# Two attention layers over a graph: value rows weighed four chunks at a time, transposed one-hots from broadcast lane rows, row ends written into place

## What was changed

- The four chunks of a group are weighed by one VectorE instruction instead of four, ahead of the four adds that used to alternate with them. TensorE and GpSimd wait for the group.
- The ordering stage also stores the lanes of the edges as a row in DRAM. In the attention layers SyncE loads 512 of them at a time, broadcast over the partitions, and ScalarE makes the transposed one-hots from them in two instructions. The bf16 copy, its transposes on TensorE and the copy back are gone.
- The ends of the rows are transposed straight into the places of the PSUM tiles `back` and `ahead`, which the scans read, instead of being copied by VectorE.
- ScalarE copies the carries, instead of VectorE. The carry product takes a row of the one-hots as its weights instead of a row made by VectorE, and the difference of maxima is min(gap, 0).

```diff
@@ -640,6 +646,11 @@
                                  bass.AP(tensor=k.keys.tensor, offset=0, ap=[[P, SB], [SB * P, NS], [1, P + 2]]))\
                         .then_inc(s_key_rows, 16)
 
+                sp.wait_ge(s_lane_h, 2)
+                sp.dma_start(k.lane_rows_a[0:NC * P].rearrange("(q p e) -> p q e", q=CQ, e=P), lane_h[:, :, :])\
+                    .then_inc(s_lane_out, 16)
+                sp.dma_start(k.lane_rows_a[NC * P:].rearrange("(o e) -> o e", o=1), no_lane[:, :]).then_inc(s_lane_out, 16)
+                sp.wait_ge(s_lane_out, 32)
                 sp.wait_ge(s_lowest, 1)
                 with nc.allow_non_contiguous_dma(reason="a few hundred numbers"):
                     sp.dma_start(k.lowest.rearrange("n s b -> b n s"), lowest[0:SB, :, :]).then_inc(s_lowest_out, 16)
...
@@ -691,6 +702,8 @@
                 step(nc.vector.tensor_scalar(own[:, :, :], lane_f[:, :, :], float(P), None, ALU.is_lt))
                 nc.vector.scalar_tensor_tensor(keys[:, :, :], dst_f[:, :, :], 1.0, own[:, :, :], ALU.add,
                                                ALU.mult).then_inc(s_keyed, 1)
+                nc.vector.memset(no_lane[:, :], -1.0).then_inc(s_lane_h, 1)
+                nc.vector.tensor_copy(lane_h[:, :, :], lane_f[:, :, :]).then_inc(s_lane_h, 1)
                 dve.wait_ge(s_src, 16 * CQ)
                 nc.vector.tensor_copy(src_f[:, :, :], src_rows[:, :, :]).then_inc(s_ready, 1)
                 dve.wait_ge(s_rec_b, 16)
...
@@ -1012,7 +1025,7 @@
 
         idx = new("idx", [P, RING, G], I32)
         gathered = new("gathered", [P, RING, G, width], F32)
-        is_lane_b = new("is_lane_b", [P, 2, G, P], BF16)
+        lane_row = new("lane_row", [P, 2, G * P], BF16)
         is_lane = sb("is_lane", [P, RING, G, P])
         values = sb("values", [P, 2, G, sum_w])
...
         passes = sb("passes", [1, H, SB + 1])
         passes_back = sb("passes_back", [1, H, SB + 1])
         carries = sb("carries_row", [1, 2, H, SB])
-        new_top = sb("new_top", [1, H])
+        gap = sb("gap", [1, H])
         less = sb("less", [1, H])
-        on_lane = sb("on_lane", [1, P])
         carried = sb("carried", [P, 2 + H])
         factor = sb("factor", [P, H])
-        ps_turn = tmp.enter_context(nc.psum_tensor(f"{name}_ps_turn", [P, 2, G, P], BF16))
+        ps_ends = tmp.enter_context(nc.psum_tensor(f"{name}_ps_ends", [1, 2, H, SB + 1], F32))
         ps_rows = tmp.enter_context(nc.psum_tensor(f"{name}_ps_rows", [P, 2, G, D if dots else P], F32))
         ps_scan = tmp.enter_context(nc.psum_tensor(f"{name}_ps_scan", [P, 512], F32))
         ps_sums = tmp.enter_context(nc.psum_tensor(f"{name}_ps_sums", [P, BANKS, 512], F32))
-        ps_x, ps_ends = ps_scan[:, 0:P], ps_scan[0:1, P:3 * P]
+        ps_x, ahead, back = ps_scan[:, 0:P], ps_ends[:, 0, :, :], ps_ends[:, 1, :, :]
         ps_carried = ps_scan[:, 3 * P:3 * P + 2 + H]
         ps_max, ps_largest = ps_scan[:, 0:P], ps_scan[:, P:2 * P]
-        s_idx, s_go, s_lane, s_turned, s_cols, s_rows = (sem(n) for n in ("idx", "go", "lane", "turned", "cols", "rows"))
+        s_idx, s_go, s_sp_go, s_lane, s_near, s_cols, s_rows = (
+            sem(n) for n in ("idx", "go", "sp_go", "lane", "near", "cols", "rows"))
+        s_row = [sem(f"row{n}") for n in range(2)]
+        s_passed, s_carries = sem("passed"), sem("carries")
         s_landed = [sem(f"landed{n}") for n in range(RING)]
         s_passes, s_flags, s_dst_sum, s_abs = (sem(n) for n in ("passes", "flags", "dst_sum", "abs"))
-        s_lane_b, s_prod, s_score, s_stage, s_x, s_local, s_ends = (
-            sem(n) for n in ("lane_b", "prod", "score", "stage", "x", "local", "ends"))
+        s_prod, s_score, s_stage, s_x, s_local, s_ends = (
+            sem(n) for n in ("prod", "score", "stage", "x", "local", "ends"))
         s_chain, s_carry, s_max, s_turned_back, s_less, s_weight, s_factor = (
             sem(n) for n in ("chain", "carry", "max", "turned_back", "less", "weight", "factor"))
         s_step, s_start, s_values, s_extra, s_sums, s_added, s_scaled = (
...
@@ -1079,13 +1091,25 @@
             return (s_landed[c], 16 * G * (a + 1)) if c >= 0 else (s_landed[c + RING], 16 * G * a)
 
         with nc.Block() as block:
+            @block.sync
+            def _(sp):
+                def groups(i, first):
+                    for u in range(2):
+                        g = 2 * i + u
+                        if not first:
+                            sp.wait_ge(s_near, g - 1)
+                            sp.sem_inc(s_sp_go, 1)
+                        sp.dma_start(lane_row[:, u, :], k.lane_rows_a[at(g * G * P, G * P)].partition_broadcast(P))\
+                            .then_inc(s_row[u], 16)
+                rounds(sp, NS * SG // 2, groups)
+
             @block.gpsimd
             def _(pool):
                 def groups(i, first):
                     for c in range(RING):
                         g = RING * i + c
                         if not first:
-                            pool.wait_ge(s_values, G * (g - RING + 1))
+                            pool.wait_ge(s_values, g - RING + 1)
                         pool.wait_ge(s_idx, g + 1)
                         pool.sem_inc(s_go, 1)
                         for j in range(G):
...
@@ -1108,19 +1132,19 @@
                                                    bias=k.lane_a[:, at(g * G + j, 1)], scale=-1.0)
                     ins.then_inc(s_abs, 1)
                     act.wait_ge(s_abs, g + 1)
-                    if n >= 2:
-                        act.wait_ge(s_turned, g - 1)
-                    nc.scalar.activation(is_lane_b[:, c % 2, :, :], is_lane[:, c, :, :], ACT.Relu, bias=1.0,
-                                         scale=-1.0).then_inc(s_lane_b, 1)
-                    act.wait_ge(s_lane_b, g + 1)
                     nc.scalar.activation(is_lane[:, c, :, :], is_lane[:, c, :, :], ACT.Relu, bias=1.0,
                                          scale=-1.0).then_inc(s_lane, 1)
 
-                def columns(g, u, n):
-                    act.wait_ge(s_turned, g + 1)
+                def turned_lanes(g, u, loaded, n):
+
+                    act.wait_ge(s_row[u], 16 * loaded)
                     if n >= 2:
                         act.wait_ge(s_rows, g - 1)
-                    nc.scalar.copy(lane_is[:, u, :, :], ps_turn[:, u, :, :]).then_inc(s_cols, 1)
+                    lanes_of = lane_is[:, u, :, :].rearrange("p j e -> p (j e)")
+                    nc.scalar.activation(lanes_of, lane_row[:, u, :], ACT.Abs, bias=k.own_lane[:, 0:1],
+                                         scale=-1.0).then_inc(s_near, 1)
+                    act.wait_ge(s_near, g + 1)
+                    nc.scalar.activation(lanes_of, lanes_of, ACT.Relu, bias=1.0, scale=-1.0).then_inc(s_cols, 1)
 
                 def come_in(a, v, first, last, between):
                     for q in range(SG):
...
@@ -1129,7 +1153,7 @@
                         if q == 0:
                             between(0)
                         if not (last and q == SG - 1):
-                            columns(g + 1, (c + 1) % 2, n + 1)
+                            turned_lanes(g + 1, (c + 1) % 2, SG * a + (c + 1) // 2 + 1, n + 1)
                         if n >= SG:
                             act.wait_ge(*landed(a, c - SG))
                         name_rows(g + SG, (c + SG) % RING)
...
@@ -1157,6 +1181,11 @@
                         nc.scalar.copy(passes[:, :, :], k.passes_on[:, at(s, 1), :].to_broadcast([1, H, SB + 1]))
                         nc.scalar.copy(passes_back[:, :, :], k.passes_back[:, at(s, 1), :].to_broadcast([1, H, SB + 1]))                            .then_inc(s_passes, 1)
                     if q == 1:
+                        act.wait_ge(s_passed, s + 1)
+                        if not (first and v == 0):
+                            act.wait_ge(s_carry, s)
+                        nc.scalar.copy(carries[:, 1, :, :], pass_back[:, :, 1:])
+                        nc.scalar.copy(carries[:, 0, :, :], pass_on[:, :, 0:SB]).then_inc(s_carries, 1)
                         act.wait_ge(s_less, 2 * s + 1)
                         if not (first and v == 0):
                             act.wait_ge(s_scaled, s)
...
-                columns(0, 0, 0)
+                turned_lanes(0, 0, 1, 0)
                 periods(act, come_in, work_out)
 
             @block.tensor
             def _(pe):
-                def turn(g, u, n):
-
-                    pe.wait_ge(s_lane_b, g + 1)
-                    if n >= 1:
-                        pe.wait_ge(s_cols, g)
-                    for j in range(G):
-                        ins = nc.tensor.transpose(ps_turn[:, u, j, :], is_lane_b[:, u, j, :], k.ident_b[:, :])
-                    ins.then_inc(s_turned, 1)
-
                 def rows(g, u, n, j, tiles):
...
@@ -1243,14 +1259,13 @@
                 def nothing(*chunk):
                     pass
 
-                def work_out(a, v, q, first, turn_next=nothing, row_of_next=nothing):
```

(83 more changed lines are left out.)

## The computation

```python
h = jnp.maximum(_layernorm(x, axis=-1), 0.0)
# second layer
sim = jnp.einsum('hed,hed->eh', q[:, c], k[:, r]) * scale     # r, c = src, dst
m = jax.ops.segment_max(sim, c, num_segments=bs)
p = jnp.exp(sim - m[c])
attn = p / jax.ops.segment_sum(p, c, num_segments=bs)[c]
agg = jax.ops.segment_sum(attn.T[..., None] * v[r], c, num_segments=bs)
x = x + agg @ Wo.T + bo
# third layer
logits = jax.nn.leaky_relu(a_src[src] + a_dst[dst], 0.2)
ex = jnp.exp(logits - jax.ops.segment_max(logits, dst, num_segments=n)[dst])
alpha = ex / jax.ops.segment_sum(ex, dst, num_segments=n)[dst]
out = jax.ops.segment_sum(xl[src] * alpha[:, :, None], dst, num_segments=n).reshape(n, H * C) + bias
```

## Baseline

| | before |
|---|---|
| median time of three runs, us | 4637.5 |
| the profiled execution's own time, us | 4640.09 |
| span of its profile, us | 4638.4 |
| VectorE busy, of the whole span | 2899.0 us (62%) |
| TensorE busy, of the whole span | 2690.6 us (58%) |
| gathers of the second layer | start 1577.1 to 2410.9 us |
| gathers of the third layer | start 2613.6 to 3269.5 us |
| 1600 to 2400 us: TensorE, VectorE, ScalarE, GpSimd busy, us | 552.62, 673.57, 382.05, 406.11 |
| 2650 to 3280 us: the same | 439.26, 509.56, 390.84, 409.65 |
| granted TensorE clock in these two | 0.83, 0.73 of full speed |
| mean ns in 1600 to 2400 us of L1398, L1399, L1403, L1404, L1406, L1408 | 274, 268, 258, 237, 336, 160 |

### Profiler output for the unedited kernel

The page is one execution under the profiler, slowest core; times in us unless marked ns, Lnnn a source line. Parts: engine busy times, 40 slices in busy tenths (PEclk is TensorE's granted clock), DMA queues, the critical chain, the costliest instruction groups (busy, mean ns, idle before and its releaser), DMA issues. The chain is left out here.

```text
span 4638.4 us, 64129 instructions
## 1 busy us (share of the span) xinstructions
PE 2690.6 (58%) x9990; PEld 1656.6 (36%) x9991; DVE 2899.0 (62%) x6714; ACT 1890.0 (41%) x5471; POOL 2261.8 (49%) x2227
## 2 busy tenths in 40 slices
PE   0000000255556677666765466767356999999698
PEld 0000000233434455555553344444223444444366
DVE  7700000455555488888886788888866777777545
ACT  1122222133332344444440466666213666666421
POOL 1877775477771255445540366666103555555200
PEclk9999999977777888788887777777678999999899
DMA  4011116333332454444441233333224555555600
GB/s 123 6 7 7 7 7 24 97 103 102 105 103 39 148 146 136 132 134 141 140 114 40 75 92 91 91 91 91 21 73 149 162 161 161 162 162 164 170 0 28
DMA packets 309413, 441.02 MB, mean 95 GB/s; under 512 B 159808, under 2 KB 214909, under 8 KB 309222
## 3 DMA queue, kind: packets, MB, share of 16 engines
q0 software_dynamic: 127648, 356.11, 28.7%
q1 hardware_dynamic: 180412, 79.99, 7.7%
q10 hardware_dynamic: 1296, 4.32, 0.2%
HBM read 396.97 MB, written 43.11 MB: 95 GB/s over the span
## 5 line engine op out<-in xcount | busy, mean ns | idle before, releaser
L1092 POOL DMA_INDIRECT l_gathered<-value_key_table,l_idx x448 | 432.5, 965 | 558.1 <-DVE x_nodes L1363 283.0
L1817 POOL DMA_INDIRECT x_nodes<-dst_table,m_idx x440 | 435.7, 990 | 517.3 <-ACT m_idx L1825 383.4
L1092 POOL DMA_INDIRECT l_gathered<-xl_table,l_idx x448 | 437.2, 976 | 421.4 <-ACT l_idx L1100 202.4
L375 POOL DMA_INDIRECT rec_b<-row_b,at_b x425 | 526.9, 1240 | 229.4 <-ACT row_b L364 123.4
L954 POOL DMA_INDIRECT l_gathered<-h_table,l_idx x440 | 417.3, 948 | 227.8 <-issue 110.0
L1531 PE MATMUL l_ps_sums<-l_values,l_is_lane 128*128 128x257 f32 x880 | 323.9, 532 | 326.7 <-ACT l_values L1507 326.6
L1917 PE MATMUL m_ps_sums<-x_nodes 128*128 128x512 f32 x880 | 462.7, 608 | 0.9 <-ACT x_nodes L1874 0.7
L1357 DVE TENSOR_TENSOR sums<-sums,l_ps_sums 128x264 f32 (+1 forms) x896 | 384.3, 429 | 106.4 <-PE l_ps_sums L1240 71.4
L1904 PE MATMUL m_ps_hidden<-src_parts,m_lane_is 128*128 x880 | 401.0, 537 | 58.6 <-issue 56.3
L1240 PE MATMUL l_ps_sums<-l_values,l_is_lane 128*128 128x272 f32 x896 | 353.9, 531 | 117.4 <-DVE l_values L1363 91.6
L1240 PE MATMUL l_ps_sums<-x_nodes 128*128 128x264 f32 x896 | 323.9, 477 | 158.6 <-DVE x_nodes L1363 104.4
(11 more groups left out here) (324 smaller groups left out, 5950.3 us busy)
## 6 DMA issues: line engine op xcount, KB each, us to landing
m_lane_row<-lane_rows SPq DMA_DIRECT2D x88, 160.0 KB, 4.2
l_gathered<-value_key_table,l_idx POOLq DMA_INDIRECT x448, 3.7
l_gathered<-xl_table,l_idx POOLq DMA_INDIRECT x448, 2.8
l_gathered<-h_table,l_idx POOLq DMA_INDIRECT x440, 2.8
x_nodes<-dst_table,m_idx POOLq DMA_INDIRECT x440, 4.0
rec_b<-row_b,at_b POOLq DMA_INDIRECT x425, 2.7
value_key_table<-p_slots SPq DMA_DIRECT2D x26, 256.0 KB, 2.0
x_table<-x_nodes SPq DMA_DIRECT2D x2, 3328.0 KB, 11.3
```

Of the source, the lines that this page charges most:

```text
L375: pool.indirect_dma_start(k.rec_b, bass.IndirectOffsetOnAxis(at_b[:, j:j + 1], 0), row_b[:, j, :], None).then_inc(s_done[j], 16)
L1092: pool.indirect_dma_start(gathered[:, c, j, :], None, table, bass.IndirectOffsetOnAxis(idx[:, c, j:j + 1], 0))\
L1817: pool.indirect_dma_start(gathered[:, c, :], None, table, bass.IndirectOffsetOnAxis(idx[:, u, j:j + 1], 0))\
```

## A guess before measuring

It took the loop of VectorE, TensorE and ScalarE in the two attention layers as the bound. Gains of 20 + 14 (carries), 11 (one-hots) and 0 (weighing), less 3 (lane rows), gave 42 us off: 4596 us, range 4555 to 4640.

## Measured

New time over old: 1.0378, so slower.

The changed kernel takes 4813.18 us (four runs, 4811.49 to 4814.94) against 4637.09 us: ratio 1.0378, interval 1.036 to 1.0396, 176 us slower. The forecast was 4596 us. The profiled execution spans 4812.0 us. The prediction counts the two attention layers as first and second; here they are the second and the third layer of the network, as in the sections before it.

What follows compares the result with a forecast made beforehand.

Steps and rivals of the forecast that it cites:

- The step on weighing: Attention layers: one four-chunk weighing, then four adds, takes 3.0 us against 2.7 for four alternating pairs; values ready earlier; counted zero.
- its strongest way to the other side: Second layer's two banks: TensorE's sums wait 0.5 us in three of four groups; third layer 0.27 each; 4655 us; slower 0.15.
- The step on the carries: Attention loops: six small VectorE instructions leave, two ScalarE copies and a hop enter; gain 20 us second layer, 14 third.
- the 20 us of gain forecast there: Carries in the network's second layer: net 0.7 us a period off the chain TensorE waits for, 20 us in all.
- the 11 us expected of the transposed one-hots: Both attention layers: TensorE's transposes and their hop to ScalarE go, ScalarE's own work unchanged; 11 us gain.
- The lane rows: Ordering stage: the lane rows' two stores and first load cost about 3 us.

## Afterwards

### Why the prediction was wrong

**Main cause.** Weighing four chunks at once, ahead of their adds, is the larger part of the 176 us: with the weighing alone put back to one instruction for each chunk (and the loop's code moved, see the last point) the kernel took 4674.9 us, 138 us less than the changed one. The carries on ScalarE are the other part: with them alone put back on VectorE it took 4749.1 us, 64 us less. With both put back it took 4639.2 us, as much as the kernel before (4637.8 us, ratio 1.0003). The two overlap by 28 us (138 + 64 against 174): counted from that kernel, group weighing by itself adds 110 us and the carries on ScalarE by themselves 36. All else in the change comes to nothing in sum.

**The step on weighing, counted as zero, failed.** It held that the four-chunk instruction saves about as much as the order costs, 3.0 us for a weighing and four adds against 2.7 for four pairs. Two terms were too small.
- Adds in a row. Each adds to the node sums and waits for the one before. I took its 425 ns and a hop (the time from one instruction's end to the start of one that waited for it) of a few hundredths. The rows of the changed kernel's third layer say 0.65 us from start to start, with 0.21 us of waiting for VectorE's own result:

```profile
3074.70 1.28 DVE L1376 TENSOR_TENSOR l_values<-l_gathered,wvkq 128x1024 f32<-128x1024 f32 x1
3075.90 0.42 DVE L1370 TENSOR_TENSOR sums<-sums,l_ps_sums 128x272 f32 x1
3076.54 0.44 DVE L1370 TENSOR_TENSOR sums<-sums,l_ps_sums 128x272 f32 x1 [0.22 <-PE l_ps_sums L1256]
3077.19 0.44 DVE L1370 TENSOR_TENSOR sums<-sums,l_ps_sums 128x272 f32 x1 [0.21 <-DVE sums L1370]
3077.84 0.44 DVE L1370 TENSOR_TENSOR sums<-sums,l_ps_sums 128x272 f32 x1 [0.21 <-DVE sums L1370]
3078.20 0.25 DVE L1340 TENSOR_REDUCE wvkq<-l_ps_rows 128x32 f32<-128x96 f32 x1
```

  A weighing and four adds take 3.5 us here, not 3.0; before, a weighing filled each such gap, at 0.68 us a pair. With the weighing put back, the third layer fell by 43 us (728.9 to 685.7), 1.6 us a period, though it has four banks for sums. In the traces of these two kernels, as means of 24 periods, the fourth group takes 3.58 against 2.90 us and the first three together 9.45 against 8.22, of which 0.45 comes back between them. In the fourth group the three waits of 0.21 us between the adds make nearly all of the difference. In the first group the adds wait 0.4 to 0.6 us each for TensorE's sums instead. No run parts the two.
- Banks, in the second layer with its two. TensorE's third sum of a group waits for the first add, which now comes behind a whole weighing. The prediction named this as its strongest way to the other side, at 0.5 us in three groups of a period, with 0.27 us a group in the third layer, and gave 4655 us (its terms come to 4661 us or a little more). The kind was right and the size about half: the second layer lost 94 us by the weighing (913.6 against 820.0) where these terms give 42, and the third 43 where they give 23 to 30. At the fourth group the stretch from the weighing to the next products grew from 3.80 to 5.63 us as a mean of 24 periods. TensorE stood idle for 2.07 us instead of about 1.5, and in every period its clock was at the lower of its two levels behind the stand, 1.06 to 1.09 us for a pair of products instead of 0.6, where before that was so in five of 24. The traces show the two together; that the longer stand brings the level down is not shown. With nothing changed but two adds put ahead of that one weighing, the stand fell to 0.94 us, the lower level came in every second period only, the mean was 3.91 us, the second layer gave back 46 of its 92 us, and the kernel 39. The third layer, with four banks, gave back nothing (733.5 us for 728.9). With one weighing for each chunk the second layer gave back all of it (820.0 us; 821.7 before).

**The step on the carries, counted as 34 us of gain, failed in the third layer.** It priced two ScalarE copies and a hop at 0.8 us and never asked where they stand in ScalarE's queue. They stand behind the one-hots of the step, 1.9 us, and those first wait for two row sums of TensorE. VectorE waited 3.5 us a period for the carried values instead of 0.6, and the third layer lost 68 us (728.9 against 660.5 with the copies on VectorE). Not the hop but the place is at fault: with the copies kept on ScalarE and put ahead of the one-hots the layer took 659.3 us.

In the second layer the copies' place was worth little beside group weighing (912.7 us with them on VectorE, 913.6 changed). Beside one weighing for each chunk the layer took 820.0 us with the copies on ScalarE and 839.7 with them on VectorE. That is the 20 us of gain forecast there, but by luck: VectorE's wait for the carried values did not fall, it was 0.9 us a period with the copies on ScalarE and 0.5 with them on VectorE. What differed was the clock at the fourth group: with the copies on VectorE its stretch takes 4.9 to 5.1 us, partly at the lower level, in eight of 24 periods and 3.4 to 3.5 in the others, with them on ScalarE 3.4 to 3.5 in all. Why the level falls in the one and not in the other stays open.

The step also counted six small VectorE instructions as gone. Five are: by the instruction counts, 6714 before and 5762 changed, 672 of the difference are weighings and 280 are five in each of 56 periods. The difference of maxima still takes two.

**The gain that was right in kind, and where it went.** With both parts put back, three fewer small VectorE instructions a period are left (6546 in all for 6714), and no transposes. In the third layer this shows, 635.3 us against 643.4. In the second it does not, 839.7 against 821.7. The waits between 1700 and 2300 us of that kernel have

```profile
DVE x_nodes L1435 <- PE l_ps_scan L1290: 45.6, 19, 2.4
```

where the kernel before has

```profile
DVE x_nodes L1430 <- PE l_ps_scan L1279: 28.9, 20, 2.4
```

The eight row products (the products that spread the queries over the edges) that stand ahead of this transpose took

```profile
1989.31 3.78 PE L1222 MATMUL l_ps_rows<-query,wvkq 128*128 x8
```

against this in the kernel before:

```profile
1921.48 2.63 PE L1207 MATMUL l_ps_rows<-query,wvkq 128*128 x8
```

The granted clock of the 3.78 us is 0.50, the lower level throughout; that of the 2.63 us is 0.73, a change of level on the way. Between 1700 and 2300 us it was 0.75 to 0.79 in every kernel without the transposes, and 0.83 before. That the missing transposes are what lets it fall is likely, since nothing else goes from TensorE, but no run put them back. A lower mean clock need not cost time: with one weighing for each chunk and the copies on ScalarE it was 0.78, the wait above was 2.4 us in every period, and the layer still took 820.0 us, because the weighing of the first three groups (8.55 us for 9.15) and of the fourth (3.45 for 3.80) was shorter. So in the second layer the 11 us expected of the transposed one-hots are not seen as such, and no run prices them by themselves.

**The lane rows, counted as 3 us of cost,** showed none: the second layer's gathers start 1.4 us earlier than before.

**A trap on the way.** With one part alone put back, and code left where it fell, the times were 4820.3 and 4716.3 us, and 4683.0 with both: by the first, the carries cost nothing. Those kernels stood for about 4 to 6 us at each turn of the third layer's loop, while code was fetched: 35 to 38 transfers of 8 KB on an instruction queue in 400 us, where the changed kernel had none. With thirty idle stores ahead of the loop, which do nothing but move its code, they had one at most and were 71, 41 and 44 us faster. The verdicts above use the moved kernels.

### What to carry to other kernels

Before merging small instructions into one, see what they were interleaved with: here each short weighing filled the latency of an add that depends on the one before, and let a PSUM bank come free early. A copy moved to an idle engine can cost what stands ahead of it in that engine's queue, with the waits of that work, and not its own duration; here it paid to put it first. When an experiment changes a loop's number of instructions, look at the instruction queue before believing its time. Before an account is built on one place of a timeline, look at the same place in the other periods.

### What the hardware showed that was not expected

- Code placement. VectorE's loop of the third layer is refetched in every turn, or not at all, for a shift of some ten instructions: the kernel with the carries on VectorE has, counted in the program, 12 more of VectorE's instructions than the changed one, 2 of them in this loop, and fetches five blocks of 8 KB a turn (35 in 400 us). The moved kernels do not. The Trainium skill, in "Runtime: NRT & Kernel Launch", section "Instruction fetch mechanics", says that a taken branch to code outside the window held on the engine makes it fetch before it goes on. By that rule the trace agrees; it gives the refill as 16 KiB blocks, and these packets are of 8 KB. No run here shows the window's size.
- The length of a stand did not by itself set the clock behind it. At the fourth group of the second layer a stand of 0.94 us was followed by the lower level in every second period, one of 1.5 to 1.6 us in five of 24 (the kernel before), one of 1.4 us in eight of 24 with both parts put back and in none with the weighing alone put back, and one of 2.07 us in all 24 of the changed kernel. The engine was at the higher level for the 2 us before each of them. What decides is not shown.
- A dependent add behind an add on VectorE starts 0.65 us after it, for 0.44 us of work; alternated with an independent instruction of 0.42 us the pair takes 0.68 us, so the second instruction was nearly free.
